# A fourth pair of products in high and low halves, its low half formed by an accumulating DMA

### What is the reference?

```python
def _cin_layer(h, h0, W, b):
    Wr = W.reshape(W.shape[0], Hn, Mn)
    x = jnp.einsum('bhd,bmd,ohm->bod', h, h0, Wr) + b[None, :, None]
    return jax.nn.relu(x)

e = jnp.stack([tbl_0[ids[:, 0]], ..., tbl_31[ids[:, 31]]], axis=1)     # 1024 x 32 x 64
x1 = _cin_layer(e, e, W1, b1)                 # 128 maps from 32*32 products
next_hidden, direct1 = x1[:, :64], x1[:, 64:]
direct2 = _cin_layer(next_hidden, e, W2, b2)  # 128 maps from 64*32 products
z = jnp.sum(jnp.concatenate([direct1, direct2], axis=1), axis=-1)
h = jnp.concatenate([z, dense_ctx], axis=1)
h = jnp.maximum(h @ W_top1 + b_top1, 0.0)
h = jnp.maximum(h @ W_top2 + b_top2, 0.0)
y = h @ W_top3
```

### What does the change do?

Pair 0 joins the pairs that are cut into halves. ScalarE writes minus the product, rounded, into the buffer of the low half, and the rounded product into that of the high half; GpSimd then issues a DMA that adds the unrounded product (1 MB, from on-chip memory to on-chip memory) onto the low half's buffer. Product 4 on VectorE waits for that DMA. TensorE takes pair 0 fourth instead of first, VectorE forms product 0 first in each chunk instead of third. GpSimd sums all row numbers once at the start, copies them out four columns at a time, and runs its gathers in step with the chunks, two of the adding DMAs in each of its iterations. The two large weights of the top tower are loaded behind the last chunk but one's products, into the buffer of the rotated rows.

```diff
--- before.py
+++ after.py
@@ -40,9 +40,12 @@
 ARR = (0, 0, 1, 1, 0, 1, 0, 1)
 
 
+
+SUMMED = 0
 SPLIT = (2, 4, 6)
-PE_ORDER = (0, 1, 3, 2, 5, 4, 7, 6)
-FULL = tuple(p for p in range(PAIRS2) if p not in SPLIT)
+PE_ORDER = (1, 3, 2, 0, 5, 4, 7, 6)
+PARTED = (SUMMED,) + SPLIT
+FULL = tuple(p for p in range(PAIRS2) if p not in PARTED)
 NS = len(SPLIT)
 SLOTS = 2
 TOP_STEPS = 7
@@ -78,8 +81,7 @@
         scratch = nc.dram_tensor("field_rows", [CH, KEPT, N], F32, kind="Internal").ap()
 
         ids_sb = sb("ids_sb", [P, B // REPS + JG], I32)
-        base_sb = sb("base_sb", [P, B // REPS + JG], I32)
-        row_no = sb("row_no", [P, JG], I32)
+        row_no = sb("row_no", [P, 2, JG // 2], I32)
         gathered = sb("gathered", [P, JG * D])
         fields = sb("fields", [P, 2, N])
         rot = sb("rot", [P, 2, 4, N])
@@ -91,21 +93,20 @@
         z2 = sb("z2", [P, 4, 2, N])
         z2_high = sb("z2_high", [P, SLOTS, 2, N], F32R)
         z2_low = sb("z2_low", [P, SLOTS, 2, N], F32R)
+        zs_high = sb("zs_high", [P, 2, N], F32R)
+        zs_low = sb("zs_low", [P, 2, N], F32R)
         sums1 = sb("sums1", [P, EX])
         sums2 = sb("sums2", [P, EX])
         w1_sb = sb("w1_sb", [P, 4, O])
         w5_minus_sb = sb("w5_minus_sb", [P, 1])
         w5_parts = sb("w5_parts", [P, O], F32R)
         w2_sb = sb("w2_sb", [P, 2 * len(FULL), O])
-        w2_high = sb("w2_high", [P, 2 * NS, O], F32R)
-        w2_low = sb("w2_low", [P, 2 * NS, O], F32R)
+        w2_high = sb("w2_high", [P, 2 * len(PARTED), O], F32R)
+        w2_low = sb("w2_low", [P, 2 * len(PARTED), O], F32R)
         b1_sb = sb("b1_sb", [P, 1])
         b2_sb = sb("b2_sb", [P, 1])
         feat_a = sb("feat_a", [P, B])
         feat_b = sb("feat_b", [P, B])
-        wt1a_sb = sb("wt1a_sb", [P, TOP1])
-        wt1b_sb = sb("wt1b_sb", [P, TOP1])
-        wt2_sb = sb("wt2_sb", [P, 4, TOP2])
         wt3_sb = sb("wt3_sb", [P, 2])
         bt1_sb = sb("bt1_sb", [P, 4])
         bt2_sb = sb("bt2_sb", [P, 2])
@@ -119,6 +120,10 @@
         w5_sb = z2[:, 1, 1, 0:O]
         w5_high = z2_high[:, 0, 0, 0:O]
         y_sb = z1[0:1, 0, 0, :]
+        base_sb = z2[:, 2, 0, 0:B // REPS + JG].bitcast(I32)
+
+        wt1a_sb, wt1b_sb = rot[:, 0, 0, 0:TOP1], rot[:, 0, 0, TOP1:2 * TOP1]
+        wt2_sb = rot[:, 0, 1, :].rearrange("p (t o) -> p t o", o=TOP2)
 
 
         ps1 = [ctx.enter_context(nc.psum_tensor(f"ps1_{s}", [P, 2, HALF], F32)) for s in range(2)]
@@ -126,10 +131,10 @@
         top_banks = [ps1[0][:, 0, :], ps1[0][:, 1, :], ps1[1][:, 0, :], ps1[1][:, 1, :]]
 
         ids_here = sem("ids_here")
-        w1_here, w2_here, top_here = sem("w1_here"), sem("w2_here"), sem("top_here")
+        w1_here, w2_here, dense_here, top_here = sem("w1_here"), sem("w2_here"), sem("dense_here"), sem("top_here")
         w1_ready, w5h_ready, w5_ready = sem("w1_ready"), sem("w5h_ready"), sem("w5_ready")
         w2h_ready, w2_ready = sem("w2h_ready"), sem("w2_ready")
-        feat_zero = sem("feat_zero")
+        feat_zero, ids_summed = sem("feat_zero"), sem("ids_summed")
         row_ready = sem("row_ready")
         rows_here = sem("rows_here")
         stored0, stored = sem("stored0"), sem("stored")
@@ -138,6 +143,8 @@
         z1_ready, z5_ready, z5h_ready, z5_split = sem("z1_ready"), sem("z5_ready"), sem("z5h_ready"), sem("z5_split")
         z2_ready, high_ready = sem("z2_ready"), sem("high_ready")
         low_ready = sem("low_ready")
+        minus_ready, summed_high_ready, summed_low_here = (sem("minus_ready"), sem("summed_high_ready"),
+                                                           sem("summed_low_here"))
         mm1_done, mm2_done = sem("mm1_done"), sem("mm2_done")
         x1_ready = sem("x1_ready")
         x1_arr_here = [[sem(f"x1_arr_here{s}_{cp}") for cp in range(2)] for s in range(2)]
@@ -180,10 +187,9 @@
             sp.dma_start(w2_all, w2).then_inc(w2_here, 16)
 
             sp.wait_ge(feat_zero, 1)
-            sp.dma_start(feat_b[0:DENSE, :], dense).then_inc(top_here, 16)
-            for dst, src in ((wt1a_sb, wt1a), (wt1b_sb, wt1b), (wt2_sb, wt2), (wt3_sb, wt3), (bt1_sb, bt1),
-                             (bt2_sb, bt2)):
-                sp.dma_start(dst[:], src).then_inc(top_here, 16)
+            sp.dma_start(feat_b[0:DENSE, :], dense).then_inc(dense_here, 16)
+            for dst, src in ((wt3_sb, wt3), (bt1_sb, bt1), (bt2_sb, bt2)):
+                sp.dma_start(dst[:], src).then_inc(dense_here, 16)
 
             def load_fields(i, k, dst=fields):
                 sp.dma_start(dst[:, 0, :], window(i, k, 0, step=0)).then_inc(fields_here, 16)
@@ -242,6 +248,9 @@
                 phase(i, 0)
                 phase(i, 1)
             spread_x1(LOOPS, 1)
+            sp.wait_ge(z2_ready, PAIRS2 * (CH - 1))
+            for dst, src in ((wt1a_sb, wt1a), (wt1b_sb, wt1b), (wt2_sb, wt2)):
+                sp.dma_start(dst, src).then_inc(top_here, 16)
             sp.wait_ge(y_ready, 2)
             sp.dma_start(y, y_sb).then_inc(y_stored, 16)
             sp.wait_ge(y_stored, 16)
@@ -252,31 +261,65 @@
             pool.memset(feat_b[:], 0.0).then_inc(feat_zero, 1)
             pool.wait_ge(ids_here, 32)
 
-            def row_numbers(g):
-
-                cols = bass.ds(g * JG, JG)
-                pool.tensor_tensor(row_no[:], ids_sb[:, cols], base_sb[:, cols], op=ALU.add).then_inc(row_ready, 1)
-                pool.wait_ge(row_ready, g + 1)
-
-            def gathers():
-
-                for j in range(JG):
+            pool.tensor_tensor(ids_sb[:], ids_sb[:], base_sb, op=ALU.add).then_inc(ids_summed, 1)
+            pool.wait_ge(ids_summed, 1)
+
+            def row_numbers(g, part):
+
+                cols = bass.ds(g * JG + part * (JG // 2), JG // 2)
+                pool.tensor_copy(row_no[:, part, :], ids_sb[:, cols]).then_inc(row_ready, 1)
+
+            def gathers(part):
+
+                for n in range(JG // 2):
+                    j = part * (JG // 2) + n
                     pool.indirect_dma_start(gathered[:, j * D:(j + 1) * D], None, table,
-                                            bass.IndirectOffsetOnAxis(ap=row_no[:, j:j + 1], axis=0)
+                                            bass.IndirectOffsetOnAxis(ap=row_no[:, part, n:n + 1], axis=0)
                                             ).then_inc(rows_here, 16)
 
-            row_numbers(0)
-            gathers()
-            pool.wait_ge(stored0, 16 * STORES)
-            row_numbers(1)
-            with pool.Fori(1, GROUPS) as g:
-                gathers()
+            def store_group(g):
+
                 pool.wait_ge(rows_here, 16 * JG * (g + 1))
                 for qp in range(2):
                     for again in range(2):
                         store(pool, g, qp, again, stored)
-                pool.wait_ge(stored, 16 * STORES * g)
-                row_numbers(g + 1)
+
+            def add_product():
+
+                pool.dma_start(zs_low[:].bitcast(F32), z2[:, SUMMED % 4, :, :],
+                               accum_op=ALU.add).then_inc(summed_low_here, 16)
+
+            row_numbers(0, 0)
+            row_numbers(0, 1)
+            pool.wait_ge(row_ready, 2)
+            gathers(0)
+            gathers(1)
+            pool.wait_ge(rows_here, 16 * JG)
+            row_numbers(1, 0)
+            row_numbers(1, 1)
+            pool.wait_ge(row_ready, 4)
+            pool.wait_ge(stored0, 16 * STORES)
+            gathers(0)
+            gathers(1)
+            store_group(1)
+            row_numbers(2, 0)
+            with pool.Fori(0, GROUPS - 2) as i:
+                pool.wait_ge(stored, 16 * STORES * (i + 1))
+                pool.wait_ge(row_ready, 2 * i + 5)
+                pool.wait_ge(minus_ready, 2 * i + 1)
+                row_numbers(i + 2, 1)
+                add_product()
+                gathers(0)
+                pool.wait_ge(rows_here, 16 * (JG * (i + 2) + JG // 2))
+                pool.wait_ge(row_ready, 2 * i + 6)
+                pool.wait_ge(minus_ready, 2 * i + 2)
+                row_numbers(i + 3, 0)
+                add_product()
+                gathers(1)
+                store_group(i + 2)
+            for c in range(CH - 4, CH):
+                pool.wait_ge(minus_ready, c + 1)
+                add_product()
 
 
         @block.vector
@@ -291,9 +334,9 @@
             dve.wait_ge(w2_here, 16)
             for n, p in enumerate(FULL):
                 dve.tensor_copy(w2_sb[:, 2 * n:2 * n + 2, :], w2_all[:, 2 * p:2 * p + 2, :]).then_inc(w2_ready, 1)
-            for n, p in enumerate(SPLIT):
+            for n, p in enumerate(PARTED):
                 dve.tensor_copy(w2_high[:, 2 * n:2 * n + 2, :], w2_all[:, 2 * p:2 * p + 2, :]).then_inc(w2h_ready, 1)
-            for n, p in enumerate(SPLIT):
+            for n, p in enumerate(PARTED):
                 dve.wait_ge(w2h_ready, n + 1)
                 dve.tensor_tensor(w2_low[:, 2 * n:2 * n + 2, :], w2_all[:, 2 * p:2 * p + 2, :],
```

(48 more changed lines are left out.)

### What does the profiler show before the change?

How to read it: one execution, slowest core, us unless ns; L and a number is a source line. 1 busy time by engine, 2 the same in 40 slices (tenths; PEclk the granted TensorE clock), 3 DMA queues, 4 the chain that set the end, 5 groups by cost and what they waited for, 6 DMA issues and landing times.

```text
span 2190.0 us, 23317 instructions
## 1 busy us (share of the span) xinstructions
PE 2152.5 (98%) x6108; PEld 1156.5 (53%) x6108; DVE 1998.5 (91%) x974; ACT 1169.3 (53%) x4623; POOL 609.7 (28%) x418
## 2 busy tenths in 40 slices
PE   4999999999999999999999999999999999999998
PEld 1555555555555555555555555555555555555553
DVE  3999999999999999999999999999999999999982
ACT  1555555555655645645645645645645645645643
POOL 5565655655655655655000000000000000000000
PEclk9999999999999999999999999999999999999999
DMA  7766767766766767766656656656656656656630
GB/s 227 179 166 168 178 168 169 177 169 169 176 169 170 175 170 170 174 171 170 156 151 148 154 152 148 154 152 148 152 152 151 152 153 150 152 151 152 151 70 0
DMA packets 105725, 342.98 MB, mean 157 GB/s; under 512 B 19457, under 2 KB 19841, under 8 KB 105586
## 3 DMA queue, kind: packets, MB, share of 16 engines
q1 hardware_dynamic: 92562, 322.24, 59.6%
q0 software_dynamic: 13152, 20.60, 3.7%
HBM read 195.97 MB, written 12.59 MB: 95 GB/s over the span
## 4 chain that ended last, share of the span: by engine, by line
PE 96%; DMA 1%; ACT 1%; DVE 1%; POOL 0%; SPq 0%; issue 0%; ACTq 0%
PE ps L523 50%; PE ps L515 24%; PE ps L489 20%; PE ps L498 1%; PE ps L580 1%; DVE z L350 1%; ACT ps L404 0%; DMA x_arr<-x 0%; POOL gathered L264 0%; DMA rot<-field_rows 0%; DVE z_low L336 0%; PE ps L585 0%; PE ps L574 0%; PE ps L575 0%; DMA gathered<-in_table,row_no 0%
## 5 line engine op out<-in xcount | busy, mean ns | idle before, releaser
L350 DVE TENSOR_TENSOR z<-x_arr,rot 128x2048 f32<-128x2048 f32 x512 | 1154.3, 2286 | 115.2 <-PE ps L523 103.9
L523 PE MATMUL ps<-z,w_sb 128*128 128x512 f32 x2560 | 1143.4, 594 | 7.3 <-DVE z L350 7.2
L404 ACT ACTIVATE ps<-ps,b_sb 128x64 f32<-128x64 f32 x2048 | 597.9, 319 | 347.1 <-PE ps L515 347.0
L523 PEld LDWEIGHTS ps<-z,w_sb 128*128 128x128 f32 x2560 | 487.2, 190 | 547.4 <-issue 521.1
L404 ACT ACTIVATION_READ_ACCUMULATOR ps<-ps,b_sb 128x1 f32 x2048 | 492.2, 240 | 0.0
L264 POOL DMA_INDIRECT gathered<-in_table,row_no x256 | 449.8, 1757 | 104.1 <-issue 102.9
L436 ACT ACTIVATE z_high<-z 128x2048 fp32r<-128x2048 f32 x192 | 367.2, 1913 | 192.9 <-DVE z L350 192.7
L489 PE MATMUL ps<-z,w_sb 128*128 128x512 f32 x1024 | 460.4, 593 | 3.9 <-DVE z L322 3.9
L336 DVE TENSOR_TENSOR z_low<-z,z_high 128x2048 fp32r<-128x2048 f32 x192 | 438.9, 2286 | 6.3 <-ACT z_high L436 6.3
L515 PE MATMUL ps<-z_high,w_high 128*128 128x512 f32 x768 | 318.5, 495 | 0.0
L489 PEld LDWEIGHTS ps<-z,w_sb 128*128 128x128 f32 x1024 | 194.6, 190 | 224.7 <-issue 213.7
(11 more groups left out here) (32 smaller groups left out, 293.7 us busy)
## 6 DMA issues: line engine op xcount, KB each, us to landing
rot<-field_rows SPq DMA_DIRECT2D x256, 512.0 KB, 5.9
x_arr<-x SPq DMA_DIRECT2D x128, 512.0 KB, 7.7
x_arr<-x SPq DMA_DIRECT2D x256, 256.0 KB, 6.0
fields<-field_rows SPq DMA_DIRECT2D x63, 512.0 KB, 3.9
fields<-field_rows SPq DMA_DIRECT2D x63, 256.0 KB, 4.3
field_rows<-gathered POOLq DMA_DIRECT2D x62, 128.0 KB, 4.7
gathered<-in_table,row_no POOLq DMA_INDIRECT x256, 5.6
field_rows<-gathered POOLq DMA_DIRECT2D x62, 64.0 KB, 5.1
```

The costliest lines, as they stand in the source:

```text
L350: dve.tensor_tensor(z2[:, p % 4, :, :], x1_arr[:, k, 2 * ARR[p]:2 * ARR[p] + 2, :], rot[:, k, TILE[p]:TILE[p] + 1, :].to_broadcast([P, 2, N]),
L404: last = act.activation(ps[rows, half, at:at + D], ps[rows, half, at:at + D], ACT.Relu, bias=bias[rows, :], accum_out=sums[rows, e:e + 1])
L523: last = pe.matmul(ps[:, half, :], w2_sb[:, 2 * FULL.index(p) + a, :], z2[:, p % 4, a, half * HALF:(half + 1) * HALF], start=(begin and a ...
```

### How long did it take before?

| | |
|---|---|
| median of 3 runs | 2192.73 us (2191.51 to 2193.34) |
| profiled execution | 2191.64 us, span 2190.0 us |
| PE busy | 2152.5 us (98%) |
| DVE busy | 1998.5 us (91%) |
| ACT busy | 1169.3 us (53%) |
| POOL busy | 609.7 us (28%), all in the first half of the span |
| chain that ended last | PE 96% |
| one product of a pair on DVE (L350) | 2286 ns, 512 times |
| one low half on DVE (L336) | 2286 ns, 192 times |
| hardware DMA queue | 322.24 MB, 59.6% of the 16 engines' span |

### What was predicted before the run?

The prediction took TensorE to bound the kernel: 2192.7 us, less 40 for pair 0 in halves over 64 chunks, plus 3 at the start, gives about 2156 us, range 2140 to 2200.

### What happened to the run time?

New time over old: 1.0439, so slower.

The changed kernel takes 2288.3 us (2287.30 to 2288.94, 4 runs) against 2192.12 us: a ratio of 1.0439 (95% interval 1.0420 to 1.0457). It is slower by 4.4%, where 1.7% faster was forecast. The profiled execution took 2288.93 us, its span is 2287.2 us.

A forecast was written before the change was run, and what follows sets the result against it.

The forecast's parts named there:

- a split pair saves TensorE 0.63 us: Pair 0 on TensorE: 3.43 us full, 2.80 split, so 0.63 us less per chunk, 40 us over 64 chunks.
- TensorE sets the pace: Steady chunks: TensorE busy 700.00 of 700.00 us, so a chunk takes its time, about 33.4 us; VectorE works 31.7.
- the DMA was the risk: Product 4 overwrites product 0's buffer and must wait for the adding DMA; up to 1.1 us over, VectorE's slack takes it.
- the sum that decides: Between product 0 and product 4: of 16.2 us, negated copy and row copy leave some 11 for issue and landing.
- the row copy at 2.8 us or less: GpSimd's copy of row numbers, ahead of the adding DMA in each chunk, was put at 2.8 us or less.
- the estimate of 8 to 12 us: Landing of the 1 MB adding DMA, which also reads its destination; a plain 512 KB load lands in 5.9 us.
- 1.1 us of slack in a chunk: VectorE's spare time per chunk beside TensorE, said to shrink from 1.7 to about 1.1 us.
- The prediction's own losing case: DMA lands after 13.5 us or more, VectorE stalls 2.5 us per chunk less 1.1 slack: about 2245 us; slower 0.18.
- 3 us for the start: Start of the kernel: summing 264 columns of row numbers ahead of the first gather may cost 3 us.

### Why was the prediction wrong: a copy of four columns that takes 5.6 us?

**The main cause.** The changed kernel takes 2288.3 us and not 2192.1 because, in 60 of 64 chunks, GpSimd copies four columns of row numbers in front of the DMA that adds the product onto the low half. Among VectorE's products this copy takes 5.56 us. The DMA goes out that much later, lands 10.6 us after its issue, and VectorE stands still for 2.6 to 2.7 us until it may write product 4 into the buffer of product 0, which the DMA reads. With GpSimd's loop written out and the order kept, the kernel took 2286.1 us; with the loop written out and the DMA issued first, the copy behind it, 2163.4 us; with the copy made before the wait for the negated product, 2160.7 us, both against 2189.9 us for the kernel before on that chip. With half of the DMA's bytes and the copy left in front, it took 2160.3 us: the wait is the end of a sum, and the copy is the term of it that needn't be there.

**That a split pair saves TensorE 0.63 us, and that TensorE sets the pace: right once the copy is out of the way, not in the kernel as built.** A chunk took 32.9 us before (the mean distance between equal instructions of successive chunks in the timeline; the prediction read off 33.4 us, which is too much). With the DMA ahead of the copy it is 32.27 us, so 0.63 us less, and TensorE is busy for 700.00 of 700.00 us again. Pair 0 in halves takes 2.80 us in the changed kernel (1522.74 - 1519.94, its first matmul to the next pair's). But there a chunk takes 34.5 us, set by the waits, and TensorE is busy for 669.58 of 700 us.

**That the DMA was the risk, and the form of that risk: right.** The prediction wrote the sum that decides: negated copy, row copy, issue and landing, against about 16.2 us of other work of VectorE between product 0 and product 4. The other work was 15.7 us (end of product 0 at 1533.98, end of the low half ahead of product 4 at 1549.72). The DMA landed 10.6 us after 1541.71, which is 18.3 us after the end of product 0, and 18.3 - 15.7 = 2.6 us is the wait.

**The step that failed: the row copy at 2.8 us or less.** The prediction took 2796 ns, the mean for eight columns before, as an upper bound, since four columns are fewer. It measured 5.56 us. The columns don't matter: at the start, where VectorE is idle, eight took 0.20 us and four 0.18 us. In the steady part the copy waits for VectorE. All 60 such copies of the changed kernel end 0.05 us after the end of a VectorE instruction, and all 60 at the same one: they pass by two changes from product to product, and end where the third product has ended and a shorter subtraction (L371) begins. The copy starts 5.55 us ahead of that subtraction and is 5.57 us long; with the DMA ahead of it, it starts 4.53 us ahead of the same one and is 4.55 us long. The trace of the kernel before held this already. 28 of its 33 lengths were 2.4 to 4.0 us, and those 28 ended at the same subtraction, which is L328 there, as here:

```profile
478.91 2.97 POOL L258 TENSOR_TENSOR row_no<-ids_sb,base_sb 128x8 int32 x1 [5.53 <-DMA field_rows<-gathered]
479.53 2.28 DVE L322 TENSOR_TENSOR z<-fields,rot 128x2048 f32<-128x2048 f32 x1
481.85 1.22 DVE L328 TENSOR_TENSOR z_parts<-z,z_parts 64x1024 fp32r<-64x1024 f32 x1
```

So the mean of 2.8 us was a wait, not a cost of the columns, and the new place of the copy, earlier in the row of products, made the wait longer. The 2.8 us too many (5.56 - 2.8) are as much as the 2.64 us that product 4 waited.

This is what the Trainium skill says in "SBUF — State Buffer", section "Who interferes with whom": a VectorE instruction with two inputs in SBUF contends with a GpSimd instruction that reads SBUF, since both need the shared read interface. The trace agrees: the products have two such inputs, the copy reads SBUF, and it took 5.56 us beside them and 0.2 us without them. No run changed what either engine reads, so that the interface is the reason is argued here and not shown. Nor is it shown at which ends of VectorE's instructions the copy is let in: with the copy made before the wait, 52 of 60 were let in at a change between two instructions whose records overlap by 0.08 us, while the row ahead of the subtraction let none in at such a change. VectorE did not pay: its products took 2287 ns with the copy beside them and 2286 before.

**The landing: inside the estimate of 8 to 12 us, but not a constant.** It was 10.6 us as issued, behind the copy and within 0.2 us of the loads of the fields, and 7.3 us (median) for the same 1 MB when it was issued 0.6 us after the negated copy, five microseconds ahead of those loads. The kernel with half of the DMA's bytes kept the copy in front, and its DMA was done after 6.8 to 7.8 us beside those loads and after 4.3 to 4.4 us ahead of them, so the loads slow the landing. The late issue thus cost twice, about 5 us of delay and 3.3 us of slower landing; 2.6 of it showed as a wait, the rest was covered by VectorE's other work. Either alone would have been hidden, by the same sum as an estimate: 18.3 - 3.3 = 15.0 us with a landing of 7.3, and 18.3 - 2.8 = 15.5 us with a copy of 2.8, against 15.7.

**What a wait of 2.6 us costs.** The prediction gave VectorE 1.1 us of slack in a chunk (32.27 - 31.2), which is right, and took it off the stall. But the late product 4 also makes its high half late, then the sums on ScalarE and the high half of pair 6, for which VectorE waits another 0.52 us. VectorE's work of 31.2 us (663.09 of 700 us, in chunks of 32.9) with 3.2 us of waits is 34.4 us, and 34.47 was measured between equal instructions of successive chunks. The prediction's own losing case, about 2245 us, blamed a landing of 13.5 us; by its terms that is a stall of 1.9 + 2.8 + 13.5 - 16.2 = 2.0 us, not 2.5, and a time of some 2214 us. It lies on the side of the measured time, but the cause that it names is not the one that was found.

**The start.** It costs some 7 us: product 0 now stands first in VectorE's order and waits for x1 of the first chunk, with the products for layer 1 of the second chunk behind it, so that the result of layer 1 for the third chunk is copied out at 101.9 us, before at 95.4. That lag grows to 97.0 us at the 62nd chunk, 1.53 us in each, and 97.2 is what the span grew. The prediction had put 3 us for the start, and on another cause, the sum of the row numbers, which took 0.73 us. With the wait gone the lag of 7 us stays, and 61 chunks save 0.63 us each: 2189.9 + 7 - 38 is about 2159 us on the chip of those runs. 2160.7 and 2163.4 were measured; the few us between were not followed up.

### What carries over to other kernels?

A tiny instruction in front of a transfer that somebody waits for must be priced where it will stand, beside what the neighbouring engine does there, and not by its mean elsewhere or by its size: look at the spread of its lengths, and at what the neighbour does at its end. When an engine with 20 us of idle time in each chunk has something to prepare, prepare it before the wait, or behind the urgent issue. And a new ring of dependences through four engines and a DMA is best summed term by term against the time of the slack engine, since a miss of 3 us in one term turned a gain of 1.2% into a loss of 4.4%.

### What did the runs show of the hardware?

- GpSimd's small copy of row numbers ended 0.04 to 0.05 us after the end of a VectorE instruction in nearly all of its steady chunks (60 of 60 in the changed kernel, 60 and 59 of 60 in the two reordered ones). In one row it waited through three back-to-back products, 5.56 us, and ended with the first break (1541.76 against 1541.74 us); elsewhere the change from one product to the next let it in after 0.2 to 2.2 us. What makes the difference is open.
- Issuing a gather on GpSimd was stretched in the same row: 5.04 us there, 1.08 us behind the break, 0.94 to 1.20 us at the start of the kernel. Issuing the adding DMA was not: 0.85 to 1.00 us in every chunk of every kernel.
- An accumulating DMA of 1 MB within the on-chip memory landed in 7.3 us (median) when issued about 5 us ahead of the field loads and in 10.6 us beside 0.75 MB of field loads and the first rotated rows. The share of the DMA engines' time rose from 0.62 to 0.84 with the DMA issued first, and TensorE stayed at 700.00 of 700.00 us.
